# Selective attention: query chunks in the order 0, 3, 2, 1, and penalties subtracted by VectorE on two heads, by POOL on two

### What does this kernel compute?

```python
att = jnp.einsum('bhid,bhjd->bhij', q, k) / jnp.sqrt(jnp.float32(hd))
att = jnp.where(causal[None, None], att, neg_inf)
S = jax.nn.relu(att[:, 0])
...
FF = jnp.cumsum(S_shifted, axis=1)
att = att - FF[:, None]
...
att = jnp.where(keep[:, None], att, neg_inf)
y = jax.nn.softmax(att, axis=-1) @ v
y = y.transpose(0, 2, 1, 3).reshape(B, T, C)
return y @ w_proj.T + b_proj
```

### What does the change do?

The chunks of a batch are taken in the order 0, 3, 2, 1. VectorE subtracts the penalties of heads 0 and 1 in one instruction, ScalarE copies heads 2 and 3, and POOL subtracts theirs in one instruction for each head. FF becomes one tile with two regions, one for chunk 0 and one for the others; the penalties of the first chunk 3 are loaded at the start, and those of later chunks by new rules. The units of chunks 0 and 3 are not held back; those of the others for 1 + nq tiles. The turned penalties for chunk 3 are loaded at the first tile of chunk 0. The maxima of a step are transposed one tile later.

```diff
-    GH, ND = 4, 1
+    GH, ND = 4, 2
...
-    nq = lambda s: s % 16 // 4
+
+    ORDER = (0, 3, 2, 1)
+    nq = lambda s: ORDER[s // 4 % 4]
+    chunk = lambda s: s // 16 * 4 + nq(s)
...
-            there = ahead % 4 or n >= ended[ahead - 1] + 2 * (nq(ahead) + 1)
+            there = ahead % 4 or nq(ahead) in (0, 3) or n >= ended[ahead - 1] + 1 + nq(ahead)
...
-    turned_at = [-1] + [min(ended[s] + 1, first_tile[s] - 1) for s in range(1, NS)]
+    turned_at = [-1] + [min(ended[s] + 2, first_tile[s] - 1) for s in range(1, NS)]
...
-        FF = sb("a0_FF", [P, 4, T])
+        FF = sb("a0_FF", [P, (10 + 58) * P])
...
-                out = probs[:, n % 3, ND:GH, c0:CHUNK]
                 pool.wait_ge(t_copied, n + 1)
-                pool.tensor_tensor(out, out, FFT[:, J:J + 1, c0:CHUNK].broadcast_to([P, GH - ND, CHUNK - c0]), ALU.subtract).then_inc(t_added[1], 1)
+                for h in HEADS[1]:
+                    m = pool.tensor_tensor(probs[:, n % 3, h, c0:CHUNK], probs[:, n % 3, h, c0:CHUNK], FFT[:, J, c0:CHUNK], ALU.subtract)
+                m.then_inc(t_added[1], 1)
...
-                if s:
-                    sp.wait_ge(max_done, first_unit[s])
+                if s >= 8 and nq(s) == 0:
+                    sp.wait_ge(max_done, first_unit[s - 12])
+                elif s >= 8:
+                    sp.wait_ge(max_done, first_unit[s - 4 if nq(s) == 3 else s])
...
             load_v(0)
+            load_penalties(4)
             load_v(1)
...
-                for r in range(4, NS, 4):
-                    if ended[r - 1] == n - 1:
+                for r in range(8, NS, 4):
+
+                    if nq(r) and ended[(r - 4 if nq(r) == 3 else r) - 1] == n - 1:
                         load_penalties(r)
+                if s == 8 and J == 0:
+                    load_penalties(16)
...
-                    if J == 0:
-                        for new in range(njs[s], njs[s + 1]):
-                            load_turned(s + 1, new)
+                if s % 4 == 0 and J == 0 and s + 4 < NS and nq(s) == 0:
+
+                    if s:
+                        sp.wait_ge(t_added[0], n)
+                        sp.wait_ge(t_added[1], n)
+                    for new in range(njs[s], njs[s + 4]):
+                        load_turned(s + 4, new)
```

More of the change, by code:

```diff
@@ L1050, in selective_attention @@
         ones_set = sem("ones_set")
-        ff_loaded = [sem(f"ff_loaded{t}") for t in range(4)]
+        ff_loaded = [[sem(f"ff_loaded{odd}{t}") for t in range(4)] for odd in range(2)]
         fft_loaded = [sem(f"fft_loaded{J}") for J in range(16)]
@@ L1062, in selective_attention, with ff @@
         block = ctx.enter_context(nc.Block())
+        def ff(s, t):
+            q4 = nq(s)
+            at = (0 if q4 else 58 * P) + (4 * q4 * t + t * (t + 1) // 2) * P
+            return FF[:, at:at + (4 * q4 + t + 1) * P]
         start_of = lambda s, J: max(0, J - 4 * nq(s)) * P
-        fft_count = lambda s, J: (s // 16 * (4 - J // 4) + nq(s) - J // 4 + 1) * 16
+        fft_count = lambda s, J: sum(J < 4 * (nq(4 * r) + 1) for r in range(s // 4 + 1)) * 16
         outputs_before = lambda s, J: s if J >= 1 else s - 1
@@ L1096, in load_penalties @@
             def load_penalties(s):
-                if s:
-                    sp.wait_ge(max_done, first_unit[s])
+                if s >= 8 and nq(s) == 0:
+                    sp.wait_ge(max_done, first_unit[s - 12])
+                elif s >= 8:
+                    sp.wait_ge(max_done, first_unit[s - 4 if nq(s) == 3 else s])
                 for t in range(4):
-                    n_keys = (4 * nq(s) + t + 1) * P
-                    sp.dma_start(FF[:, t, 0:n_keys], FFQ[s // 4, :, t, 0:n_keys]).then_inc(ff_loaded[t], 16)
+                    sp.dma_start(ff(s, t), FFQ[chunk(s), :, t, 0:(4 * nq(s) + t + 1) * P]).then_inc(ff_loaded[s // 4 % 2][t], 16)
             def load_turned(s, J):
                 c0 = start_of(s, J)
-                sp.dma_start(FFT[:, J, c0:CHUNK], FFK[s // 4, :, J, c0:CHUNK]).then_inc(fft_loaded[J], 16)
+                sp.dma_start(FFT[:, J, c0:CHUNK], FFK[chunk(s), :, J, c0:CHUNK]).then_inc(fft_loaded[J], 16)
             def store_y(s):
@@ L1279, in max_chunk @@
                 if s % 4 == 0 and h == 0 and ch == 0:
-                    dve.wait_ge(ff_loaded[t], (s // 4 + 1) * 16)
+                    dve.wait_ge(ff_loaded[s // 4 % 2][t], (s // 8 + 1) * 16)
                 dve.wait_ge(max_ready, i + 1)
-                dve.tensor_tensor_reduce(trash[:, i % 2, 0:w], max_ps[:, i % 2, 0:w], FF[:, t, ch * CHUNK:ch * CHUNK + w],
+                dve.tensor_tensor_reduce(trash[:, i % 2, 0:w], max_ps[:, i % 2, 0:w], ff(s, t)[:, ch * CHUNK:ch * CHUNK + w],
                                          1.0, -BIG, ALU.subtract, ALU.max, accum_out=part_max[:, h * 4 + t, ch:ch + 1]).then_inc(max_done, 1)
```

### Where does the old version spend its time?

The page is one execution under the profiler, slowest core; times in us unless marked ns, Lnnn a source line. Parts: engine busy times, 40 slices in busy tenths (PEclk is TensorE's granted clock), DMA queues, the critical chain, the costliest instruction groups (busy, mean ns, idle before and its releaser), DMA issues. The chain is left out here.

```text
span 5456.9 us, 58963 instructions
## 1 busy us (share of the span) xinstructions
PE 3999.3 (73%) x20677; PEld 1783.9 (33%) x20677; DVE 3117.3 (57%) x7374; ACT 2377.0 (44%) x3095; POOL 2368.6 (43%) x1250
## 2 busy tenths in 40 slices
PE   4424867756777827777777778659968999999997
PEld 2202545544454612222222222134213333333333
DVE  4413776945695935677746778333335565555651
ACT  1005352644454413566664666724214444444443
POOL 0021101021101153566764666700117787787786
PEclk9766799976798955788876888879889999999998
DMA  4641212031212142422122331028230110101002
GB/s 163 213 163 46 71 39 105 21 116 47 77 34 92 44 152 73 108 68 75 43 79 67 76 109 39 26 89 286 90 126 13 36 36 26 49 15 34 20 3 101
DMA packets 258976, 418.58 MB, mean 77 GB/s; under 512 B 38112, under 2 KB 190172, under 8 KB 248336
## 3 DMA queue, kind: packets, MB, share of 16 engines
q1 hardware_dynamic: 234976, 297.07, 17.7%
q0 software_dynamic: 22096, 117.60, 5.9%
q10 hardware_dynamic: 1632, 0.39, 0.0%
HBM read 255.85 MB, written 158.55 MB: 76 GB/s over the span
## 5 line engine op out<-in xcount | busy, mean ns | idle before, releaser
L1079 POOL TENSOR_TENSOR a_probs<-a_probs,a_FFT 128x1536 f32<-128x1536 f32 (+1 forms) x320 | 947.3, 2967 | 551.3 <-ACT a_probs L1159 551.1
L1762 POOL TENSOR_TENSOR a_total<-a_total,a_probs 128x1024 f32<-128x1024 f32 x416 | 969.2, 2354 | 109.8 <-ACT a_probs L1807 109.0
L1807 ACT ACTIVATE a_probs<-a_t_ps 128x1024 f32<-128x1024 f32 x512 | 517.2, 1023 | 715.4 <-PE a_t_ps L1863 429.6
L1282 DVE CUSTOM_DVE_ANT_0 a_trash<-a_max_ps,a_FF 128x512 f32<-128x512 f32 (+3 forms) x1280 | 721.4, 606 | 93.6 <-PE a_max_ps L1196 84.5
L1196 PE MATMUL a_max_ps<-a_kg,a_qg 96*128 96x512 bf16 (+3 forms) x1280 | 471.4, 416 | 272.7 <-DVE a_part_max L1282 194.7
L1966 DVE TENSOR_REDUCE a_part_max<-a_max_ps 128x2 f32<-128x1024 f32 x362 | 443.8, 1226 | 314.0 <-PE a_max_ps L1840 312.3
L814 PE MATMUL e_count_ps<-s_FFT,ident_bf 128*128 128x256 bf16 (+1 forms) x2976 | 432.6, 297 | 229.1 <-DVE s_FFT L883 229.1
L1159 ACT ACTIVATE a_probs<-a_t_ps 128x1536 f32<-128x1536 f32 (+1 forms) x320 | 402.0, 1256 | 430.2 <-PE a_t_ps L1213 427.7
L1174 ACT ACTIVATE a_probs<-a_probs 128x2048 f32<-128x2048 f32 (+1 forms) x320 | 527.7, 1649 | 36.8 <-POOL a_probs L1079 36.4
L1858 PE MATMUL a_t_ps<-a_qg,a_kg 64*128 64x512 f32 x2048 | 527.5, 593 | 7.3 <-ACT a_probs L1807 4.6
L1840 PE MATMUL a_max_ps<-a_ks,a_qs 64*128 64x512 bf16 x2898 | 396.7, 380 | 123.8 <-DVE a_part_max L1966 69.8
(11 more groups left out here) (289 smaller groups left out, 5565.0 us busy)
## 6 DMA issues: line engine op xcount, KB each, us to landing
a_FFT<-FFK SPq DMA_DIRECT2D x56, 256.0 KB, 4.9
a_qg<-QS SPq DMA_DIRECT2D x32, 384.0 KB, 8.3
a_kg<-KS SPq DMA_DIRECT2D x8, 1536.0 KB, 9.4
a_vg<-V SPq DMA_DIRECT2D x12, 1024.0 KB, 13.0
a_kg<-KS SPq DMA_DIRECT2D x8, 1152.0 KB, 7.8
XT<-l_ln_xt SPq DMA_DIRECT2D x16, 512.0 KB, 2.6
p_xt<-XT POOLq DMA_DIRECT2D x16, 512.0 KB, 4.1
V<-p_v SPq DMA_DIRECT2D x8, 1024.0 KB, 5.9
```

What stands on the lines that cost most here:

```text
L1079: pool.tensor_tensor(out, out, FFT[:, J:J + 1, c0:CHUNK].broadcast_to([P, GH - ND, CHUNK - c0]), ALU.subtract).then_inc(t_added[1], 1)
L1282: dve.tensor_tensor_reduce(trash[:, i % 2, 0:w], max_ps[:, i % 2, 0:w], FF[:, t, ch * CHUNK:ch * CHUNK + w], 1.0, -BIG, ALU.subtract, ALU. ...
L1762: pool.tensor_tensor(total[:, s % 2, hs], before, probs[:, n % 3, hs], ALU.add).then_inc(added, 1)
L1807: act.activation(probs[:, n % 3, hs, :], t_ps[:, hs, :], ACT.Exp).then_inc(exp_done, 1)
```

### How long did it take before?

| What | Value |
|---|---|
| time, median of 3 runs | 5447.38 us (5447.28 to 5454.23) |
| the profiled execution: time, span | 5458.74 us, 5456.9 us |
| PE busy in the span | 3999.3 us (73%) |
| DVE busy | 3117.3 us (57%) |
| ACT busy | 2377.0 us (44%) |
| POOL busy | 2368.6 us (43%) |
| the change's stage, read from the trace | about 1990 to 3555 us |

### What happened to the run time?

The edit cost 3.2% of the run time.

The changed kernel takes 5620.95 us (median of 4 runs, 5609.77 to 5645.14) against 5447.33 us before: ratio 1.0321, 95% interval 1.0301 to 1.0341, or 174 us slower. The whole loss lies in the first attention: ScalarE's copy of the first step's outputs starts at 2064.8 us before and at 2062.0 us after, that of the last step at 3529.6 us and 3703.3 us, so 1464.8 us lie between them before and 1641.3 us after, 176 us more in the two profiled executions.

What follows compares the result with a forecast made beforehand. The prediction took a loop between TensorE and VectorE as the bound, with POOL setting the pace only in tiles without maxima. Its terms, +127, -54 and -15 us, summed to +58 us: 5505 us, range 5385 to 5600 us.

Steps and rivals of the forecast that it cites:

- The side: Whole kernel: predicted slower than before, chance 0.58, against 0.34 for faster and 0.08 for within 0.2%.
- What bounds the tile: Where the change acts: a loop between TensorE and VectorE, about 4.6 us a tile, with no engine full.
- The strongest way to the other side: VectorE's longer subtraction fits its idle time, POOL-bound tiles gain fully, short chunks escape low clock: about 5390 us; faster 0.34.
- The direct price per tile: Tiles with five chunks of maxima: VectorE's longer turn costs 0.55 us in about 230 of 320 tiles, +127 us.
- its later start: VectorE starts a score later, up to 0.46 us; the second group of scores shrinks as much, so nearly nothing is kept.
- 15 us for chunks that run less at the low clock: Short chunks should run less at the low clock: -15 us credited.
- The gain from POOL: POOL loses a third of 3457 ns, 1.15 us a tile; 90 other tiles gain half, 0.6 us each: -54 us.
- The order: Chunk order 0, 3, 2, 1 does not remove the bursts; short chunks should run less at low clock, -15 us.

### Why was the prediction wrong?

**The side was right, the size was not.** The forecast was 58 us slower, with 5600 us as the upper end; measured were 174 us and 5621 us. The main cause is the second head on VectorE's side: with the heads alone, in the old order of chunks, the kernel took 173 us more than before, and with the order alone 20 us less. About half of the loss (some 91 us) is what VectorE's longer and later turn costs itself, less POOL's gain; the other half (some 83 us, an estimate worked out below) is TensorE's lower clock, which that turn brought with it.

**What bounds the tile was right.** The forecast said that VectorE and TensorE take turns in the tiles (one block of 128 keys each) that also hold five units, the pieces of maxima made for later heads, so that VectorE's extra time would not vanish in its idle time, though it is idle for a fifth of the stretch that the forecast read. A second subtraction of 0.55 us that does no useful work, added to the kernel before, cost 120 us. The strongest way to the other side, that the subtraction falls into idle time, is thereby refuted as a whole. Making the first two scores ahead of VectorE's start, where one was made before, cost 55 us by itself.

**The direct price per tile was right in size, and in part by luck.** The forecast put 0.55 us on each of some 230 five-unit tiles, +127 us: 0.53 us for VectorE's longer subtraction and nearly nothing for its later start. At full TensorE clock such a tile went from 4.28 to 4.88 us, +0.60 us. But the longer subtraction alone added only 0.38 us there, so that idle time took in about a third of it, and the later start alone, with the first two scores ahead of it, added 0.21 us. The two errors cancelled. (These are means over the tiles that ran at full clock, and so estimates.)

**The step that failed is that the rest of the tile keeps its price.** The forecast multiplied 0.55 us by 230 tiles, put the clock's answer to the longer tile at nothing, and credited 15 us for chunks that run less at the low clock. In the trace the granted clock of the stage fell from 0.78 to 0.72, and of the full five-unit tiles 12 of 128 ran at full clock, against 95 of 134 before. The rows show what TensorE did before it fell: the same matmuls in a longer tile, with waits of 0.8 and 0.2 us for VectorE between them; after that the product with the values took 1.94 us instead of 1.06 us, and VectorE waits for that product in every tile. The mean of such a tile rose by 1.32 us (4.66 to 5.98), more than twice the 0.60 us at full clock. That this is a cause and not only a companion was shown by filling TensorE's waits in the five-unit tiles with useless matmuls, which add work and take none away: the changed kernel fell by 102 us to 5519 us, at a granted clock of 0.83, the kernel before by 24 us to 5428 us, at 0.81. At these nearly equal clocks the change costs 91 us; so about 174 - 91 = 83 us of the loss came through the lower clock, and the term that the forecast had at -15 us was about +83 us. That split is an estimate, since the fillers also add some work and do not bring every tile to full clock (75 of 128 full five-unit tiles in the changed kernel, 101 of 134 in the one before). The Trainium skill, "TensorE: Matmul & The Clock Gate", Part 1, says that the array's default state is throttled, at half clock, and that activity releases the throttle; the trace agrees as far as it goes, with two recorded levels only (0.5 and 1.0) and the stage's mean up from 0.72 to 0.83 when the waits were filled.

**The gain from POOL was right in size.** The forecast credited 54 us for POOL's shorter work. With POOL relieved of one head (its penalties left out) and nothing else changed the kernel gained 65 us, at a granted clock of the stage of 0.82 instead of 0.78, so part of it may be the clock's. A gain of that size is there beside the second head as well: the longer subtraction and the later start together, without relief, took 239 us, and with POOL and ScalarE relieved of a head each (the heads alone) 173 us. It was simply outweighed. Its making was only half right: POOL's work got 0.90 us shorter in a full tile (3457 to 2 x 1277 ns), not the 1.15 us of a third, and the forecast put the gain in 90 tiles without units, of which the schedule before has 74. In the long runs of such tiles the period did fall, but in the run with POOL relieved chunks 1 and 2 also got 6 to 9 us shorter each.

**The order.** The forecast expected little from it, -15 us, and by itself it gave 20 us. Beside the second head it gave nothing that can be told: the time was 1.0321 of before with the order and 1.0324 without. Why those 20 us vanish was not tried; fewer full five-unit tiles ran at full clock with it (12 of 128) than without it (27 of 134), which would fit, but is argued only.

### What carries over to other kernels?

Where two engines take turns, most of the work that is added to either can come back though both show idle time (here 0.38 of 0.55 us in a tile at full clock); find the wait that each tile ends on, not the busy share. Then ask what a longer turn does to TensorE's clock: here the same matmuls were spread over 174 us more, the granted clock fell from 0.78 to 0.72, and that lengthened the very matmuls that VectorE waits for, so that a direct cost of 0.6 us became 1.3 us a tile. A sum of durations read at one level of the clock holds only while that level does, and useless matmuls in TensorE's waits are a quick way to estimate what the clock costs.

### What did the runs show of the hardware?

Two costs, VectorE's longer subtraction (120 us) and its later start (55 us), each measured alone, took 239 us together, while in tiles at full TensorE clock they added (0.38 and 0.21 us, together 0.62 us).

Some tiny VectorE operations last until POOL's operation beside them ends. In the kernel before, in order of time:

```profile
2573.09 2.65 POOL L1079 TENSOR_TENSOR a_probs<-a_probs,a_FFT 128x1152 f32<-128x1152 f32 x1 [0.19 <-ACT a_probs L1159]
...
2574.00 0.22 DVE L1287 TENSOR_REDUCE a_neg_max<-a_part_max 128x16 f32<-128x64 f32 x1
2574.25 1.52 DVE L1291 CAST a_nm_parts<-a_neg_max 128x16 bf16<-128x16 f32 x1
...
2575.80 0.17 DVE L1293 TENSOR_TENSOR a_nm_rest<-a_neg_max,a_nm_parts 128x16 f32<-128x16 f32 x1
2576.01 0.17 DVE L1295 CAST a_nm_parts<-a_nm_rest 128x16 bf16<-128x16 f32 x1
```

The cast of 16 columns ends at 2575.77 us, when POOL's subtraction ends (2575.74 us), and the next cast takes 0.17 us. Of the stage's 32 first casts 22 began beside POOL's subtraction, and 21 of these ended within 0.05 us after it. The reduction ahead of the cast ran beside POOL too and was not held, 0.22 us. Over the stage that first cast had a mean of 1045 ns; with POOL relieved of one head it was 689 ns, and the casts and small subtractions between steps (four in each) together fell from 77 to 43 us. VectorE's subtraction, which reads PSUM and SBUF, shows nothing of the kind: 1224 ns for 1024 columns, on the line through its shorter shapes (423, 689 and 958 ns for 256, 512 and 768). The Trainium skill, "GPSIMD Engine Reference", section 1, Specifications, says that POOL shares its SBUF interfaces with VectorE and that it contends with VectorE instructions in a 2-port mode or with two SBUF inputs; the trace agrees for the small subtraction with two SBUF inputs (374 ns in the mean, 175 ns with POOL relieved), and that the casts run in such a mode is not shown.
